# Parts of a gather tile at different places of the order, and a fixed spacing of tiles

### Which function is being tuned?

```python
x = x + _L0_conv_ref(_gn(x), ...)   # focal modulation
x = x + _L1_conv_ref(_gn(x), ...)   # gated FP8 linear layers
x = x + _L2_conv_ref(_gn(x), ...)   # recurrence with convolutions
x = x + _L3_conv_ref(_gn(x), ...)   # deformable convolution, below
...
val = gather(y0i, x0i) * ((1 - wy) * (1 - wx))[..., None] + gather(y0i, x0i + 1) * ((1 - wy) * wx)[..., None] + gather(y0i + 1, x0i) * (wy * (1 - wx))[..., None] + gather(y0i + 1, x0i + 1) * (wy * wx)[..., None]
out = jnp.einsum('bhwkc,kcf->bhwf', val, kernel.reshape(KK, C, F))
return out + bias
```

### What does the change do?

A tile's parts become entries of the list of their own. At place t stand the weighing of tile t, the products of tile t - 2 and the turns of tile t - 1; the copy of a tile is put behind the next stage step, or at the next place if that comes first. The addition of six tiles' results stands behind the products that end them. The spacing of tiles, which was 1,205 / 72 = 16.7 units of weight until the last group's tables, is 9.0 throughout.

```diff
-    def pe(self, pe, t):
+    def products(self, pe, t):
-        if t >= 1:
-            c = t - 1
-            pe.wait_ge(S.e_v_free, c + 1)
...
+        pe.wait_ge(S.e_v_free, t + 1)
...
+    def turns(self, pe, t):
...
+        vw = self.vw[t % 2]
+        pe.wait_ge(S.e_vw, 2 * (t + 1) + 4)
...
-    def act(self, act, t):
+    def copy(self, act, t):
...
-    def dve(self, dve, t):
+    def weigh(self, dve, t):
...
-        if t and t % 6 == 0:
-            self.result(dve, t // 6 - 1)
...
+    def copy():
+
+        nonlocal copies
+        if copies < tiles - 1:
+            order.append(("copy", copies))
+            copies += 1
+
+    def tile(t):
+
+        nonlocal tiles
+        copy()
+        if t <= last:
+            order.append(("weigh", t))
+        if t >= 2:
+            order.append(("products", t - 2))
+            if (t - 2) % 6 == 5:
+                order.append(("result", (t - 2) // 6))
+        if 1 <= t <= last + 1:
+            order.append(("turns", t - 1))
+        tiles = t + 1
...
-        if tiles >= J * (stored + 1) + 3:
-            order.append(("store", stored))
-            stored += 1
+        if tiles >= J * (stored + 1) + 5:
+            store()
...
             order.append(("stage", s, g, k))
+            copy()
             clock += w
...
-            space = total / Deform.TILES * NGRP if tables < B - NI + 1 else 9.0
-            more()
+            space = 9.0
...
             while tiles < J * loaded and due <= clock:
-                order.append(("tile", tiles))
-                tiles += 1
+                tile(tiles)
                 due += space
-                more()
-    while tiles <= Deform.TILES:
-        order.append(("tile", tiles))
-        tiles += 1
-        more()
+    while tiles <= last + 2:
+        tile(tiles)
```

More of the change, by code:

```diff
@@ new lines, in products @@
+        pe.wait_ge(S.e_v_free, t + 1)
+        if t % 6 == 0:
+            pe.wait_ge(S.e_res, t // 6 + 1)
+        o = self.pso[:, t % 6, :]
+        for q in range(4):
+            nc.tensor.matmul(o, self.vt[:, q, :], T.wk[:, q, :], start=(q == 0), stop=False)
+        last = nc.tensor.matmul(o, self.vt5[:, :], T.wk5[:, :], start=False, stop=True)
+        if t % 6 == 5:
+            last.then_inc(S.e_o_full, 1)
+    def turns(self, pe, t):
+        nc, T, S = self.nc, self.T, self.S
+        vw = self.vw[t % 2]
+        pe.wait_ge(S.e_vw, 2 * (t + 1) + 4)
+        for q in range(5):
+            nq = min(2, KK - 2 * q)
+            if q == 4 and t % 6 == 0:
+                pe.wait_ge(S.e_res, t // 6 + 1)
+            dst = self.psv[:, q, :] if q < 4 else self.psw
+            for a in range(4):
+                last = nc.tensor.matmul(dst, vw[:, a, 2 * q:2 * q + nq, :].rearrange("p k c -> p (k c)"), T.ident[:, :],
+                                        start=(a == 0), stop=(a == 3), is_transpose=True)
+        last.then_inc(S.e_v_full, 1)
@@ L2012, in act_begin @@
     def act_begin(self, act):
         pass
-    def act(self, act, t):
+    def copy(self, act, t):
         nc, S = self.nc, self.S
[L2017 to L2020, removed]
+        act.wait_ge(S.e_v_full, t + 2)
+        nc.scalar.activation(self.vt[:, :, :], self.psv, ACT.Copy)
+        nc.scalar.activation(self.vt5[0:C, :], self.psw, ACT.Copy).then_inc(S.e_v_free, 1)
@@ L2024, in dve_begin @@
         dve.sem_inc(self.S.e_vw, 4)
-    def dve(self, dve, t):
+    def weigh(self, dve, t):
         nc, S, v = self.nc, self.S, self.nc.vector
         m, j = divmod(t, J)
[L2029 to L2045, removed]
-        if t and t % 6 == 0:
-            self.result(dve, t // 6 - 1)
+        u, k = m % 2, t % self.NB
+        half = j // (J // 2)
+        if j % (J // 2) == 0:
+            if j == 0:
+                dve.wait_ge(self.i_in[u], 32 * (m // 2 + 1))
+            dve.wait_ge(S.e_vw, 2 * t + 4)
+            src = self.cws[:, u, J // 2 * half:J // 2 * (half + 1), :]
+            v.tensor_copy(self.cwp.rearrange("p j k c -> p j (k c)"), src).then_inc(S.e_cw, 1)
+            dve.wait_ge(S.e_cw, 2 * m + half + 1)
+        dve.wait_ge(S.e_v_full, t)
+        for part, (k0, k1) in enumerate(self.PARTS):
+            dve.wait_ge(self.gin[k][part], (t // self.NB + 1) * (k1 - k0) * 16)
+            w = self.cwp[:, j % (J // 2), k0:k1, :]
+            dst = self.vw[t % 2][:, :, k0:k1, :].rearrange("p a k c -> p k a c")
+            v.tensor_tensor(dst, self.gb[k][:, 4 * k0:4 * k1, :].rearrange("p (k a) c -> p k a c", a=4),
+                            bc(w, [128, k1 - k0, 4, C], 3), ALU.mult).then_inc(S.e_vw, 1)
     def result(self, dve, r):
@@ L2071, in plan, with load, store @@
     total = sum(w for _, _, w in steps)
-    order, clock, due, tiles, ready, loaded, tables, stored = [], 0.0, 0.0, 0, 0, 0, 0, 0
-    def more():
-        nonlocal loaded, stored
-        if loaded < ready and (loaded < 2 or tiles >= J * (loaded - 1) + 6):
-            order.append(("load", loaded, tables, ready))
-            loaded += 1
-        if tiles >= J * (stored + 1) + 3:
-            order.append(("store", stored))
-            stored += 1
+    order, clock, due, tiles, ready, loaded, tables, stored, copies = [], 0.0, 0.0, 0, 0, 0, 0, 0, 0
+    last = Deform.TILES - 1
+    def copy():
[15 more added lines that the diff above has]
+        tiles = t + 1
+        if loaded < ready and (loaded < 2 or tiles >= J * (loaded - 1) + 6):
+            load()
+        if tiles >= J * (stored + 1) + 5:
+            store()
+    def load():
+        nonlocal loaded
+        order.append(("load", loaded, tables, ready))
+        loaded += 1
+    def store():
+        nonlocal stored
+        order.append(("store", stored))
+        stored += 1
     for g in range(NGRP):
@@ L2154, in _ @@
                     stages[n].pe(pe, *more)
-                elif kind == "tile":
-                    E.pe(pe, n)
+                elif kind == "products":
+                    E.products(pe, n)
+                elif kind == "turns":
+                    E.turns(pe, n)
         @block.scalar
@@ L2162, in _ @@
                     stages[n].act(act, *more)
-                elif kind == "tile":
-                    E.act(act, n)
+                elif kind == "copy":
+                    E.copy(act, n)
         @block.vector
@@ L2172, in _ @@
                     stages[n].dve(dve, link, *more)
-                elif kind == "tile":
-                    E.dve(dve, n)
+                elif kind == "weigh":
+                    E.weigh(dve, n)
+                elif kind == "result":
+                    E.result(dve, n)
 def build(nc, ins, out):
```

### What does the profiler show before the change?

One profiled execution on the slowest core, in us unless ns is written; L12 is line 12 of the kernel. 1 busy time (PEld: TensorE's weight loads), 2 busy tenths in 40 slices (PEclk: granted clock), 3 DMA queues, 4 the chain that ended last, 5 costly groups with the idle time before them and its releaser, 6 DMA issues.

```text
span 7604.8 us, 72247 instructions
## 1 busy us (share of the span) xinstructions
PE 4456.5 (59%) x29296; PEld 4018.7 (53%) x29296; DVE 2916.1 (38%) x3821; ACT 1751.7 (23%) x3402; POOL 2585.5 (34%) x2617
## 2 busy tenths in 40 slices
PE   4943555687554765678655575568755475553334
PEld 4832545676443655577533465567644365543333
DVE  4357332423476233323267423242337622221211
ACT  2133242211132233211123223221113222310000
POOL 0000003232354333333345333333235433356665
PEclk9855555576566555568566555558656655566666
DMA  3811733285233633347222734328522363333322
GB/s 60 151 28 27 119 103 83 64 175 100 62 84 85 145 110 95 72 114 157 63 80 77 143 106 108 83 64 177 95 62 83 86 145 105 89 97 98 97 89 78
DMA packets 841192, 733.76 MB, mean 96 GB/s; under 512 B 644164, under 2 KB 721380, under 8 KB 837764
## 3 DMA queue, kind: packets, MB, share of 16 engines
q1 hardware_dynamic: 716444, 389.23, 25.5%
q0 software_dynamic: 124416, 339.90, 15.7%
HBM read 612.97 MB, written 117.51 MB: 96 GB/s over the span
## 4 chain that ended last, share of the span: by engine, by line
PE 36%; DVE 21%; another core or an unknown queue 18%; issue 11%; ACT 7%; SPq 3%; DMA 2%; POOL 0%; DVEq 0%; ACTq 0%
PE b_p L483 7%; PE e_pv L2008 5%; DVE e_vw L2044 4%; PE d_p L1400 3%; SPq L1337 2%; PE d_p L1419 2%; PE a_p L611 2%; PE c_p L887 2%; PE f_p L1705 2%; PE c_p L895 2%; PE e_pw L1995 1%; PE a_p L605 1%; DVE gn_red L434 1%; DVE l_g L1236 1%
## 5 line engine op out<-in xcount | busy, mean ns | idle before, releaser
L1979 POOL DMA_INDIRECT e_gb<-corner_table,e_idx x2592 | 2570.5, 992 | 4986.7 <-DVE e_vw L2044 2943.7
L2008 PE MATMUL e_pv<-shifts,e_vw 128*128 128x128 f32 x4608 | 916.5, 379 | 936.1 <-DVE e_vw L2044 731.1
L2008 PEld LDWEIGHTS e_pv<-shifts,e_vw 128*128 128x128 f32 x4608 | 837.1, 206 | 966.2 <-DVE e_vw L2044 750.7
L2044 DVE TENSOR_TENSOR e_vw<-e_gb,e_pc 128x1024 f32<-128x1024 f32 x576 | 752.8, 1349 | 662.3 <-remote 338.6
L1995 PE MATMUL e_pw<-wk,e_vt 128*128 128x64 f32 x2304 | 459.5, 363 | 660.2 <-ACT e_vt L2020 541.9
L1995 PEld LDWEIGHTS e_pw<-wk,e_vt 128*128 128x128 f32 x2304 | 427.5, 274 | 715.7 <-ACT e_vt L2020 569.8
L2019 ACT ACTIVATE e_vt<-e_pv 128x512 f32<-128x512 f32 x288 | 171.8, 596 | 2636.0 <-remote 1355.8
L483 PE MATMUL b_p<-b_x,b_tt 100*100 100x96 f32 x4096 | 436.9, 273 | 11.2 <-issue 11.1
L483 PEld LDWEIGHTS b_p<-b_x,b_tt 100*100 100x100 f32 x4096 | 431.6, 191 | 15.2 <-issue 14.3
L1400 PE MATMUL d_p<-d_wd,d_px 120*96 120x48 f32 x2048 | 346.1, 358 | 103.1 <-issue 39.4
L1400 PEld LDWEIGHTS d_p<-d_wd,d_px 120*96 120x96 f32 x2048 | 342.8, 257 | 106.6 <-issue 56.6
(11 more groups left out here) (303 smaller groups left out, 7265.0 us busy)
## 6 DMA issues: line engine op xcount, KB each, us to landing
b_tt<-zl SPq DMA_DIRECT2D x256, 234.0 KB
b_tt<-zl SPq DMA_DIRECT2D x128, 390.0 KB
e_gb<-corner_table,e_idx POOLq DMA_INDIRECT x2592
d_px<-x_halo SPq DMA_DIRECT2D x32, 1152.0 KB
corner_table<-f_xn SPq DMA_DIRECT2D x128, 288.0 KB
f_xall<-xpad SPq DMA_DIRECT2D x8, 2400.0 KB
x_halo<-d_xo SPq DMA_DIRECT2D x128, 144.0 KB
d_wd<-zl SPq DMA_DIRECT2D x8, 1890.0 KB, 27.8
```

Source lines behind the costliest of these rows:

```text
L1979: nc.gpsimd.indirect_dma_start(self.gb[k][:, 4 * q:4 * q + 4, :].rearrange("p a c -> p (a c)"), None, T.table[m], off)\
L2008: last = nc.tensor.matmul(dst, vw[:, a, 2 * q:2 * q + nq, :].rearrange("p k c -> p (k c)"), T.ident[:, :], start=(a == 0), stop=(a == 3), ...
L2044: v.tensor_tensor(dst, self.gb[k][:, 4 * k0:4 * k1, :].rearrange("p (k a) c -> p k a c", a=4), bc(w, [128, k1 - k0, 4, C], 3), ALU.mult).t ...
```

### What were the times without the change?

| | |
|---|---|
| time, median of 3 runs | 7583.98 us (7577.29 to 7586.05) |
| profiled execution, time | 7606.56 us |
| profiled execution, span | 7604.8 us |
| PE busy, share of the span | 4456.5 us, 59% |
| DVE | 2916.1 us, 38% |
| ACT | 1751.7 us, 23% |
| POOL | 2585.5 us, 34% |
| granted TensorE clock, mean | 0.625 |

### What did the forecast say?

Between stages it took not POOL but the engines' order, PE waiting for the same place's weighing, as what hurts. 7584 - 325 (waits) + 110 (bunched tiles) - 45 (tail additions) = 7324, about 7,320 us, between 7,050 and 7,580.

### Did it help?

Slower: a run takes 5.8% more time than it did.

The changed kernel takes 8032.17 us (median of 8 runs, 8005.91 to 8047.24) against 7586.5 us of the kernel before beside it (8 runs): a ratio of 1.0582, with a 95% interval of 1.0563 to 1.0601. It is slower by 446 us. The profiled execution has a span of 8006.0 us.

The account below looks back on a forecast made before the run.

Parts of the forecast that it names:

- Taking the parts apart should save 325 us: Between stages, about 1,110 to 6,800 us: 45% of PE's 723.7 us of waits for the weighing go, about 325 us.
- PE's 723.7 us of waits for the weighing: Tiles between stages: PE reaches a tile's turns and waits for the same place's weighing, 114 waits; most should go.
- Bunched tiles should give back 110 us: Three groups: some 12 tiles each, beyond the gathers held two ahead, cost an estimated net 3 us each, 110 us.
- POOL should not be the bound there, since it waits for DVE: Tiles between stages: POOL waited 2797.1 us for DVE's weighing to free a gather buffer, so it isn't the bound.
- The strongest way to the other side: Bunched tiles cost 36 x 13.8 = 500 us, only 300 us of waits go: about 7,780 us; slower had chance 0.18.
- the tail's full 13.8 us: POOL's pace in the tail, 400 us / 29 tiles: the most a tile beyond the gathers held ahead costs.
- The tail should save 45 us: Tail: keeps some 56 tiles and POOL's pace; additions moved behind another weighing save 45 of 125.5 us.

### Why was the prediction wrong?

The prediction was 7,320 us, faster, and the time is 8032.17 us. The main cause of the loss is that **gathers hold TensorE up while they run, whoever waits for them, and the 9.0 spacing puts more of them, closer together, under the stages a, b and c, where that costs 7 to 8 us a tile instead of the 2 to 3 us under l and d**. With seven of a tile's nine gathers left out, the kernels with parts apart take the same time at both spacings (5829.15 us at 9.0 and 5826.63 us at 16.7). With all gathers running and no weighing waiting for them the full loss is there (a ratio of 1.0582, as with the waits).

What the hold looks like: in the kernel after, in stage b, a burst of nine gathers begins at 1756.23. The timeline's columns are start, duration, instruction, and idle time before it with its releaser; left out are DVE, the weight loads, ACT's copies and the other gathers. L483 and L727 are products of stage b, L755 is ACT's step on the result of L483.

```profile
1756.23 0.95 POOL L1979 DMA_INDIRECT e_gb<-corner_table,e_idx  x1 [11.35 <-DVE e_vw L2042]
...
1763.30 0.24 PE L483 MATMUL b_p<-b_x,b_tt 100*100 100x96 f32 x1 [0.73 <-issue]
...
1763.38 0.83 PE L727 MATMUL b_p<-b_x,mirror 100*100 100x384 f32 x2
...
1766.26 0.95 POOL L1979 DMA_INDIRECT e_gb<-corner_table,e_idx  x1 [0.30 <-issue]
1769.16 0.49 ACT L755 ACTIVATE b_x<-b_p 100x384 f32<-100x384 f32 x1 [8.92 <-remote]
...
1770.35 0.90 PE L1993 MATMUL e_pw<-wk,e_vt 128*128 128x64 f32 x3 [6.14 <-ACT e_vt L2019]
```

ACT needs only the products of L483 that stand ahead of L727 on PE and DVE's step before, which ended at 1754.27, yet it starts 5.8 us after L727 did, here 1.95 us after the last gather's issue ended. PE's next wait is booked to the copy on ACT, but ACT itself was waiting for PE. With two of nine gathers the same handoff takes 0.2 us:

```profile
1562.56 0.82 PE L727 MATMUL b_p<-b_x,mirror 100*100 100x384 f32 x2
1562.76 0.49 ACT L755 ACTIVATE b_x<-b_p 100x384 f32<-100x384 f32 x1 [3.03 <-PE b_p L483]
```

This is no single case. Of the 64 such handoffs of the kernel after, 36 come more than 2 us late; with two of nine gathers and the same spacing none does. The trace's semaphore records add that in this handoff the signals of L483 and of L727 came at 1769.14 and 1769.18, 0.04 us apart, where without a burst they come 0.66 us apart. As L727 alone takes 0.83 us, this points to products that were done and whose signals were held. So it goes in 31 of the 34 late handoffs that have both signals on record. In a to c of that group ACT and DVE wait 579 us for releases that the profile calls remote, all of them by semaphores that PE alone raises; with two of nine gathers there is no such wait.

It also shows on PE itself. With the parts apart and the old spacing, late in another burst in stage b, one to three products at a time come at steps of some 0.7 us and wait for nothing that the profile shows, until about 1 us after the issue of the burst's last gather has ended:

```profile
1647.43 0.42 PE L483 MATMUL b_p<-region,b_tt 100*100 100x96 f32 x3 [0.92 <-issue]
...
1648.15 0.25 PE L483 MATMUL b_p<-region,b_tt 100*100 100x96 f32 x1 [0.30 <-issue]
...
1648.93 0.95 POOL L1979 DMA_INDIRECT e_gb<-corner_table,e_idx  x1 [0.30 <-issue]
...
1650.29 0.25 PE L483 MATMUL b_p<-region,b_tt 100*100 100x96 f32 x1 [0.92 <-issue]
1651.00 1.46 PEld L483 LDWEIGHTS b_p<-region,b_tt 100*100 100x100 f32 x7 [1.25 <-issue]
```

The products of L483 in 5 us late in that burst, and in 5 us after it, in which the next burst begins at 1667.80 and doesn't slow them yet (length, PE busy, PEld busy, granted clock, DMA share, GB/s):

```profile
1646.00:1651.00 5.00, 1.92 (x14) 1.35 (x13) 0.96 0.93 232
1665.00:1670.00 5.00, 5.00 (x60) 5.00 (x59) 1.00 1.07 180
```

Over all the time in which tiles run between stages (1,110 to 7,220 us), PE is idle without a wait that the profile shows for 508 us in the kernel after; 493 us of these lie in a burst or in the 3 us behind it, which is half of that time. With two of nine gathers it is 9 us.

A rival is that the gathers only slow the stages' own transfers. PE's waits for transfers don't bear it out: over the whole span they come to 176 us in the kernel after and to 170 us with two of nine gathers. In a to c of one group they are these, in the same order (total, times, longest):

```profile
PE b_p L483 <- DMA b_tt<-zl: 4.6, 1, 4.6
```

```profile
PE b_p L483 <- DMA b_tt<-zl: 3.6, 1, 3.6
```

Point by point:

- **Taking the parts apart should save 325 us.** The sign was right, the size too large. Alone it gains 202 us (7386.33 against 7588.23); at the new spacing 64 us (8032.17 against 8095.7). PE's 723.7 us of waits for the weighing were not pure loss. They went, and with the new spacing 936.4 us of waits ahead of the products came. Part of these is the copy's new place behind ACT's stage step: with the copy put ahead of the step the kernel took 7860.49 us, 172 us less.
- **Bunched tiles should give back 110 us.** This is the step that failed. The spacing costs 507 us with the parts together and 646 us with them apart. I priced it only by the waits for corners that POOL can't supply in time, and took a tile's cost as the same wherever it stands; what a running gather does to the stage above it I put at nothing. In one group of the kernel after, a, b and c are 393 us longer with 48 tiles (8.2 us each) than with seven of nine gathers left out; at the old spacing they are 178 us longer with 25 tiles (7.1 each), and l and d 66 us longer with 31 (2.1 each). So both the place and the closeness of the tiles cost.
- **POOL should not be the bound there, since it waits for DVE.** POOL's waits were real, but the gathers of an engine that is off the critical path can hold up another one. Busy time and waits of POOL don't show that; the late handoffs of PE do.
- **The strongest way to the other side was that bunched tiles pay the tail's full 13.8 us, about 7,780 us.** Its 500 us for the spacing come close to the measured 507, but that is luck: the mechanism is another. With the wait for gathers removed and the gathers kept, nothing came back (8076.54 us, the same ratio of 1.0582 to the kernel before beside it).
- **The tail should save 45 us.** From the start of the last instruction of stage f to the end it is 784 us before and 767 after: 17 us.

Part of the hold's price is the clock. In a to c at 9.0 units PE did nearly the same products in 589.82 us at a mean granted clock of 0.66 with all gathers, and in 491.25 us at 0.80 with two of nine; the clock has two levels, 1.2 and 2.4 GHz, and in the first case PE stood still between its products more (busy in 60% of the stretch, against 84%). That is 99 of the 393 us; the rest is idle time of PE.

What in a gather holds TensorE stays open: POOL's issuing, the packets of the transfer, TensorE's own supply of instructions and the delivery of its signals weren't told apart. The profile of the kernel after does show an instruction queue of 232 packets and 3.80 MB, 16 KB each. The Trainium skill, "Runtime: NRT & Kernel Launch", Instruction fetch mechanics, says that each engine's sequencer fetches its instructions in blocks of 16 KiB over a DMA queue of its own and that this is mostly hidden; the size agrees with the packets here, and no run here shows whether TensorE waited for such a block. Why the same gathers cost only 2 to 3 us a tile under l and d wasn't tried either; it is only argued that DVE (374 us busy of 722 before, against 231 of 691 in a to c) sets more of their pace.

### What carries over to other kernels?

Price background work by the stage that it runs under, and by what it does to the engine that bounds that stage, not by the waits of the engine that issues it: here a tile's gathers cost 7 to 8 us under some stages and 2 to 3 us under others. Change the place of a tile's parts and the spacing of tiles one at a time: the first alone made this kernel 2.5% faster, and the second alone 6.8% slower. To tell a wait for a transfer from the harm that its traffic does, let the transfer run and let nobody wait for it.

### What did the runs show of the hardware that was not expected?

Late in a burst of indirect gathers TensorE's instructions thin out: 14 products of one line in 5 us, where 60 run in 5 us soon after it. Its handoffs to ACT come late: 5.8 us in one handoff of stage b, where 0.2 us is the time without the burst, and over 2 us in 36 of 64 such handoffs of the kernel after. The signals of the two products then come 0.04 us apart, in 31 of 34 late handoffs, against 0.66 us without a burst. With seven of nine gathers left out the kernel with parts apart and the spacing of before falls from 7386.33 to 5826.63 us, of which some 1,010 us lie in the three groups (312, 326 and 371) and 494 us in the tail (768.5 to 274.4).
